# Cross attention on one core: the loads of values cut differently, products of two half-steps issued together, and the order of work between column steps changed

**Profiler page.** The page is one execution under the profiler, slowest core; times in us unless marked ns, Lnnn a source line. Parts: engine busy times, 40 slices in busy tenths (PEclk is TensorE's granted clock), DMA queues, the critical chain, the costliest instruction groups (busy, mean ns, idle before and its releaser), DMA issues.

```text
span 549.9 us, 10712 instructions
## 1 busy us (share of the span) xinstructions
PE 436.1 (79%) x4320; PEld 274.2 (50%) x4320; DVE 190.1 (35%) x324; ACT 206.7 (38%) x429; POOL 125.1 (23%) x129
## 2 busy tenths in 40 slices
PE   5799999993969883988298839984799587787955
PEld 2797787651644542555154526452546354453423
DVE  0122522202444442455144424443435344341111
ACT  2333323213444452255134622543154414435630
POOL 0313320001003510243022401250035003304242
PEclk9999999996988986999699977998699969899998
DMA  8989593342368581638254645376254744314131
GB/s 306 313 162 150 86 156 145 110 153 68 100 108 118 150 162 42 162 114 176 60 102 152 181 80 85 123 200 103 61 143 131 124 77 132 121 49 160 40 131 70
DMA packets 64740, 70.18 MB, mean 128 GB/s; under 512 B 26634, under 2 KB 52906, under 8 KB 64554
## 3 DMA queue, kind: packets, MB, share of 16 engines
q1 hardware_dynamic: 48740, 47.61, 39.5%
q10 hardware_dynamic: 15952, 21.90, 13.2%
HBM read 24.91 MB, written 10.16 MB: 64 GB/s over the span
## 4 chain that ended last, share of the span: by engine, by line
PE 57%; DMA 11%; DVE 11%; ACT 9%; ACTq 6%; issue 4%; POOL 1%; DVEq 0%; SPq 0%
PE PJ L534 10%; DMA kpack<-kp 10%; DVE m_neg L847 6%; PE SQ L459 6%; PE ST L486 5%; PE PJ L328 5%; PE ST L490 3%; PE NZ L504 3%; PE NU L405 3%; PE NZ L405 3%; PE NU L514 3%; ACT space L716 3%; ACT space L714 3%; DVE space L863 3%; PE ST L362 2%
## 5 line engine op out<-in xcount | busy, mean ns | idle before, releaser
L707 ACT ACTIVATE space<-ST 120x512 f32<-120x512 f32 x160 | 86.4, 592 | 137.8 <-PE ST L490 137.7
L847 DVE TENSOR_REDUCE m_neg<-SQ 128x8 f32<-128x616 f32 (+1 forms) x160 | 97.5, 651 | 97.5 <-PE SQ L463 97.5
L459 PE MATMUL SQ<-kpack,qpack 96*128 96x120 bf16 x640 | 57.8, 226 | 75.2 <-DMA kpack<-kp 51.0
L459 PEld LDWEIGHTS SQ<-kpack,qpack 96*128 96x128 bf16 x640 | 44.6, 102 | 103.5 <-DMA kpack<-kp 54.4
L534 PE MATMUL PJ<-wout_sb,space 64*128 64x320 f32 x320 | 57.2, 509 | 7.0 <-POOL space L950 6.0
L863 DVE TENSOR_TENSOR space<-NU,space 128x512 f32<-128x512 f32 x40 | 27.7, 692 | 92.1 <-ACT space L716 92.1
L514 PE MATMUL NU<-space,v_sb 120*32 120x256 f32 x640 | 50.5, 388 | 9.5 <-DVE space L863 9.5
L486 PE MATMUL ST<-qpack,kpack 101*120 101x256 bf16 x320 | 53.9, 293 | 2.7 <-issue 1.8
L504 PE MATMUL NZ<-space,cfs 120*32 120x256 f32 x640 | 52.2, 398 | 3.7 <-ACT space L714 3.6
L939 POOL TENSOR_TENSOR sem_low<-sem_rest,sem_mid 128x512 bf16<-128x512 f32 x8 | 9.2, 1155 | 183.8 <-ACT sem_mid L696 183.8
L534 PEld LDWEIGHTS PJ<-wout_sb,space 64*128 64x128 f32 x320 | 35.3, 224 | 26.0 <-issue 10.8
(11 more groups left out here) (63 smaller groups left out, 489.8 us busy)
## 6 DMA issues: line engine op xcount, KB each, us to landing
qpack<-q SPq DMA_DIRECT2D x96, 128.0 KB, 4.8
space<-space SPq DMA_DIRECT2D x32, 256.0 KB, 4.6
kpack<-kp SPq DMA_DIRECT2D x96, 60.0 KB, 2.7
xT_sb<-xT ACTq DMA_DIRECT2D x7, 768.0 KB, 4.9
space<-xr SPq DMA_DIRECT2D x8, 640.0 KB, 4.2
out<-space SPq DMA_DIRECT2D x8, 640.0 KB, 4.4
v_sb<-vt_d ACTq DMA_DIRECT2D x16, 192.5 KB
qpack<-q SPq DMA_DIRECT2D x96, 32.0 KB, 2.6
```

What stands on the lines that cost most here:

```text
L459: pe.matmul(SQ[j][:, LH * i:LH * i + TOK], qpack[p % 2][0:R_QK, h0 + i, cols], kpack[p % 2][0:R_QK, h0 + i, TOK * u:TOK * (u + 1)], start= ...
L707: act.activation(pt[s % 2][u], ST[u][0:TOK, :], ACT.Exp).then_inc(exped, 1)
L847: done = dve.tensor_reduce(there, b[:, :, :, t0:t1], AX_X, ALU.max, negate=True)
```

**Old kernel.**

| what | before |
|---|---|
| time, median of 3 runs (lowest to highest) | 553.94 us (551.46 to 557.03) |
| profiled execution: its time, its span | 551.7 us, 549.9 us |
| granted TensorE clock, mean over the span | 0.916 |
| TensorE busy | 436.1 us (79%) |
| ScalarE busy | 206.7 us (38%) |
| VectorE busy | 190.1 us (35%) |
| GpSimd busy | 125.1 us (23%) |
| DMA moved | 70.18 MB, mean 128 GB/s |
| chain that ended last, by engine | PE 57%, DMA 11%, DVE 11%, ACT 9%, ACTq 6% |

**Reference program.**

```python
# hidden_states (16, 256, 320), encoder_hidden_states (16, 120, 512), 20 heads of 16
text, ip = encoder_hidden_states[:, :77], encoder_hidden_states[:, 77:]
q = hidden_states @ Wq
k_text, v_text = text @ Wk, text @ Wv            # split into heads: k_h, v_h
ip_k, ip_v = ip @ Wk_ip, ip @ Wv_ip              # split into heads: ip_k_h, ip_v_h
probs = softmax(q_h @ k_h.T * scale)             # per head, over 77 tokens
text_out = probs @ v_h
scores = q_h @ ip_k_h.T * scale                  # per head, over 43 tokens
text_probs = softmax(q @ k_text.T * scale)       # over all channels at once
sem = (text_probs @ text) @ ip.T * scale
ip_probs = softmax(scores + 0.5 * sem) * spatial_mask
ip_out = ip_probs @ ip_v_h
out = (text_out + ip_out) @ Wout + bout + hidden_states
```

**Patch.** The values of a pair are loaded by five DMAs of 77, 77, 48, 32 and 11 rows in place of four of 77, 43, 77 and 43 (the 48 hold five rows more than are used). Both half-steps' value products are issued together, denominators first, and the exponentials have four pairs of buffers in place of two; `hs` has two in place of one. The order of the loops is changed on all engines: a step holds at most one other piece of work, then `rows`, then `columns`; the transposed maxima go into an SQ bank at the end of the iteration; the first half of the projection stands at step 4 and the second half at the end. Waits and their counts follow. The diff, cut; for ScalarE, VectorE and GpSimd the loops are shown as they are after:

```diff
-        pt = [[space[0:TOK, Q2 * (2 * i + u):Q2 * (2 * i + u + 1)] for u in range(2)] for i in range(2)]
-        at = 4 * Q2
+        pt = [[space[0:TOK, Q2 * (2 * i + u):Q2 * (2 * i + u + 1)] for u in range(2)] for i in range(4)]
+        at = 8 * Q2
...
-        hs = space[:, at:at + 5 * S].rearrange("p (b q) -> p b q", b=5)
-        at += 5 * S
+        hs = [space[:, at + 5 * S * i:at + 5 * S * (i + 1)].rearrange("p (b q) -> p b q", b=5) for i in range(2)]
+        at += 10 * S
...
-        v_sb = [[sb(f"v_sb{i}{u}", [TOK, 2 * C], F32) for u in range(2)] for i in range(2)]
+        v_sb = [[sb(f"v_sb{i}{u}", [P, 2 * C], F32) for u in range(2)] for i in range(2)]
...
-            def pack_queries(p, c):
+            def pack_queries(p, c, slots=range(SLOTS)):
                 need(sp, q_low, 3 * p + c + 1)
-                for s in range(SLOTS):
+                for s in slots:
...
             def iteration(i):
                 cur, old, fin, nxt = kinds(i)
-                if fin:
-                    regroup(i - 2, 1)
                 if cur:
                     need(sp, st_mm, 20 * (i - 1))
-                    pack_queries(i, 2)
-                    semantic_row(i)
+                    pack_queries(i, 2, range(0, 3))
                 if fin:
                     regroup(i - 2, 2)
+                if cur:
+                    pack_queries(i, 2, range(3, SLOTS))
+                    semantic_row(i)
...
+                if old:
+                    regroup(i - 1, 1)
                 if cur:
                     maxima_rows(i)
...
-                need(pe, mT_done, p - 1)
...
             def text_logits(p):
 
                 need(pe, q_rs, 3 * p + 3)
-                need(pe, q_low, 3 * p + 3)
+                need(pe, q_low, 3 * p + 2)
...
+                need(pe, q_low, 3 * p + 3)
...
-            def text_probs_T(p):
+            def text_probs_T(p, fin):
                 need(pe, l_normed, p + 1)
+                need(pe, o_done, TILES * (p - 3) + 1 if fin else 0)
...
-            def semantic(p):
+            def semantic(p, fin):
                 need(pe, pT_done, p + 1)
+                need(pe, o_done, TILES * (p - 3) + 2 if fin else 0)
...
                     need(pe, s_pack, p + 1)
+                    need(pe, mT_done, p)
...
-            def maxima_T(p, fin, nxt):
+            def maxima_T(p):
                 need(pe, m_split, p + 1)
-                need(pe, o_done, TILES * (p - 2) + 3 if fin else 0)
-                need(pe, pT_done, p + 2 if nxt else 0)
                 for t in range(TILES):
-                    mm = pe.transpose(PJ[0].bitcast(BF16)[0:4 * H, P * t:P * (t + 1)],
+                    mm = pe.transpose(SQ[0].bitcast(BF16)[0:4 * H, P * t:P * (t + 1)],
                                       m_parts[:, t].rearrange("p a k h -> p (a k h)"), ident_b)
...
+            def value_products(p, m):
+
+                n = 5 * p + m
+                need(pe, exped, 20 * p + 4 * m + 4)
+                need(pe, ln_done, n)
+                for b in range(2):
+                    for u in range(2):
+                        for j in range(2):
+                            g = 2 * u + j
+                            mm = pe.matmul(NZ[32 * g:32 * (g + 1), S * b:S * (b + 1)], ones[u],
+                                           pt[(2 * m + b) % 4][u][:, S * j:S * (j + 1)],
+                                           start=(b == 0), stop=True, skip_group_check=True)
                 mm.then_inc(z_mm, 1)
-                if s == 0:
-                    need(pe, d_v[p % 2], 64 * (p // 2 + 1))
-                if b == 0:
-                    need(pe, nu_done, 5 * p + m)
-                for u in range(2):
-                    for j in range(2):
-                        g, h = 2 * u + j, 2 * s + j
-                        mm = pe.matmul(NU[32 * g:32 * (g + 1), at],
-                                       v_sb[p % 2][u][:, 2 * D * h:2 * D * (h + 1)],
-                                       pt[s % 2][u][:, S * j:S * (j + 1)],
-                                       start=(b == 0), stop=True, skip_group_check=True)
+                if m == 0:
+                    need(pe, d_v[p % 2], 80 * (p // 2 + 1))
+                need(pe, nu_done, n)
+                for b in range(2):
+                    for u in range(2):
+                        for j in range(2):
+                            g, h = 2 * u + j, 4 * m + 2 * b + j
+                            mm = pe.matmul(NU[32 * g:32 * (g + 1), S * b:S * (b + 1)],
+                                           v_sb[p % 2][u][0:TOK, 2 * D * h:2 * D * (h + 1)],
+                                           pt[(2 * m + b) % 4][u][:, S * j:S * (j + 1)],
+                                           start=(b == 0), stop=True, skip_group_check=True)
                 mm.then_inc(pv_mm, 1)
...
-            def project(p, t, nxt):
+            def project(p, t):
 
                 if t == 0:
                     need(pe, hs_done, 3 * p + 3)
                     need(pe, d_wout, 16)
+                    need(pe, l_exped, min(p + 4, PAIRS))
+                    need(pe, pT_done, min(p + 3, PAIRS))
+                    need(pe, s_rest, min(p + 3, PAIRS))
+                    need(pe, o_done, TILES * p)
+                else:
                     need(pe, pT_done, min(p + 4, PAIRS))
                     need(pe, s_rest, min(p + 4, PAIRS))
-                    need(pe, mT_done, min(p + 2, PAIRS))
-                    need(pe, o_done, TILES * p)
-                else:
                     need(pe, o_done, TILES * p + 2)
...
+                if fin:
+                    value_products(i - 2, 4)
+                if nxt:
+                    queries(i + 1)
                 for s in range(STEPS):
-                    if s == 0:
-                        if nxt:
-                            queries(i + 1)
-                        if fin:
-                            value_products(i - 2, 8)
-                            value_products(i - 2, 9)
-                    if cur and s == 9:
-                        maxima_T(i, fin, nxt)
-                    if cur and s in ROWS_BEFORE:
-                        rows(i, ROWS_BEFORE[s])
+                    if nxt and s == 1:
+                        queries_last(i + 1)
+                    if nxt and s == 2:
+                        text_logits(i + 1)
+                    if fin and s == 4:
+                        project(i - 2, 0)
+                    if nxt and s == 6:
+                        text_probs_T(i + 1, fin)
+                    if nxt and s == 8:
+                        semantic(i + 1, fin)
+                    if old and s in (3, 5, 7, 9):
+                        value_products(i - 1, (s - 3) // 2)
+                    if cur:
+                        rows(i, s)
                     if old:
                         columns(i - 1, s)
-                    if nxt and s == 1:
-                        queries_last(i + 1)
                     if i == 0:
                         for item in FILL[s]:
                             filler(item)
-                    if nxt and s == L_AT:
-                        text_logits(i + 1)
-                    if cur and s in ROWS_AFTER:
-                        rows(i, ROWS_AFTER[s])
-                    if fin and s in PROJECT_AT:
-                        project(i - 2, PROJECT_AT.index(s), nxt)
-                    if old and 0 < s < 9:
-                        value_products(i - 1, s - 1)
-                    if nxt and s == T_AT:
-                        text_probs_T(i + 1)
-                    if nxt and s == S_AT:
-                        semantic(i + 1)
+                if fin:
+                    project(i - 2, 1)
+                if cur:
+                    maxima_T(i)
...
             def load_values(p):
-                need(act, pv_mm, STEPS * (p - 1))
-                for u in range(2):
-                    b = 2 * p + u
-                    act.dma_start(v_sb[p % 2][u][TEXT[u][0]:TEXT[u][1], :], vt_d[T * b:T * (b + 1)]).then_inc(d_v[p % 2], 16)
-                    act.dma_start(v_sb[p % 2][u][IP[u][0]:IP[u][1], :], vi_d[N * b:N * (b + 1)]).then_inc(d_v[p % 2], 16)
+
+                need(act, pv_mm, 5 * (p - 1))
+                b, there = 2 * p, v_sb[p % 2]
+                act.dma_start(there[0][0:T, :], vt_d[T * b:T * (b + 1)]).then_inc(d_v[p % 2], 16)
+                act.dma_start(there[1][N:TOK, :], vt_d[T * (b + 1):T * (b + 2)]).then_inc(d_v[p % 2], 16)
+                act.dma_start(there[0][T:T + 48, :], vi_d[N * b:N * b + 48]).then_inc(d_v[p % 2], 16)
+                act.dma_start(there[1][0:32, :], vi_d[N * (b + 1):N * (b + 1) + 32]).then_inc(d_v[p % 2], 16)
+                act.dma_start(there[1][32:N, :], vi_d[N * (b + 1) + 32:N * (b + 2)]).then_inc(d_v[p % 2], 16)
...
             def softmax_exp(p, s):
-                need(act, pv_mm, STEPS * p + s - 1)
+                need(act, pv_mm, 5 * p + s // 2 - 1)
                 for u in range(2):
```

(163 more changed lines are left out.)

**Predicted.** TensorE was taken as the limit, except in once-per-iteration waits for packed keys. Savings of 51 + 22 + 9.5 + 14.9 = 97 us off 551.7 gave 454; about 12 us of new waits made 466 us, range 448 to 496.

**After the run.** Faster: a run takes 12.7% less time than it did.

| what | before | after |
|---|---|---|
| time, median | 553.37 us (4 runs, 551.46 to 557.03) | 483.51 us (4 runs, 480.8 to 485.52) |
| ratio, 95% interval | | 0.8728 (0.8663 to 0.8793) |
| profiled execution: span | 549.9 us | 482.4 us |
| mean granted TensorE clock | 0.916 | 0.943 |
| TensorE busy | 436.1 us | 426.8 us |

A forecast was written before the change was run, and what follows sets the result against it.

The forecast's parts named there:

- The main cause: TensorE's seven waits for packed keys, 51.0 us, come from the 43-row value loads' tail; pieces of 48, 32 and 11 remove it.
- The other order and the joined products: Work between all column steps hides row maxima, 14.9 us; joined half-steps with four buffers remove most of VectorE's 9.5 us.
- New waits, put at 12 us: New waits after the reordering, about 12 us against the gain, by estimate under 2 us per iteration.
- the three reasons named: Queries closely follow the last output addition, maxima's rows queue behind a regroup, and the same bytes move in shorter iterations.
- The lower clock, put at 22 us: TensorE returns from the key wait at a lower clock, costing 3.2 us per iteration, 22 us in seven; this goes.
- the waits that go: TensorE's waits for packed keys, 51 us, VectorE's normalisation, 9.5 us, and row maxima, 14.9 us, disappear.
- The other side: All transfers compete, so key waits and lower clock stay; about 563 us. Slower by over 1% had chance 0.03.

**Why the prediction was right, and where its terms were off.**

The forecast was faster, 466 us in a range of 448 to 496; measured were 483.5 us, from 553.4. Direction and range held. The step that carried most of the sum held only in part, and three other terms were off in both directions, so that the time came out nearer than they did.

- **The main cause.** Once per iteration TensorE waited for the packed keys of the last four heads, 51.0 us in all, and after the change not at all. The prediction read this wait as the tail of two value loads of 43 rows, which stand ahead of the last key pieces in ScalarE's queue, and said that splitting them takes all of it away. The tail is shown: the rows of one pair's values moved over 17.7 to 19.3 us before (10.8 in the last pair), at the end with one packet in flight at a time, and over 3.2 to 6.0 us after. The split loads alone left 21.7 us of the wait and took the kernel from 554.5 to 522.2 us. The rest was a second cause in the same wait that the prediction passed over: the last key piece was issued only when TensorE was about to need it. Issuing these pieces one step earlier as well brought the wait to 3.8 us and the kernel to 503.6 us. So of the 70 us gained, roughly 30 are the split loads in the old order, 20 the earlier key pieces and 20 all else (by the ratios to the kernel before, measured beside each: 5.4%, 4.1% and 3.3%).
- **The two are not independent.** With the 43-row loads put back into the new order the kernel took 544.0 us, with 48.8 us of waits for keys: there the earlier issue of the keys took nothing off this wait. Seen from the new kernel the split loads are worth 60 us, and the time of all else in it depends on them.
- **The other order and the joined products.** The prediction said that other work between all column steps hides the row maxima, 14.9 us, and that value products issued together let VectorE finish in time, 9.5 us. From the kernel with split loads and earlier keys (503.6 us) to the changed one (483.5) the waits for maxima went from 19.2 to 1.8 us, for VectorE's numerators from 9.3 to none, for ScalarE's denominators from 8.5 to none: 35 us of waits for a gain of 20 us. Joined products, four buffers and order were not run apart, so their shares stay open.
- **New waits, put at 12 us.** They are about 29 us: 14.2 at the projection moved to step 4, 8.9 more at the first column step, and 5 to 6 for exponentials and the query remainder. The first was not among the three reasons named. ScalarE issues six DMAs, 2.9 us, right before the text exponentials, and the projection may not start before these have read their banks. With those loads moved behind the exponentials the wait vanished, but 18.2 us of waits for keys came, at no gain. The column step is where the prediction expected a wait, for the maxima's rows behind a regroup.
- **The lower clock, put at 22 us.** In the wait of 9.30 us before 328.92 TensorE's granted clock fell to 0.50, the lower of its two levels (1.2 of 2.4 GHz), and it was still there in the first 2.6 us of work. The prediction took the 3.2 us that this cost in one iteration, an output projection of 4.97 us against 2.96 and the step ahead of it, seven times. The trace of before has it in five: the projection took 4.5 to 5.0 us in four iterations and 3.8 in one, with the steps ahead 13.8 us in all; behind the last wait, of 2.24 us, nothing was slow, and in the first iteration there is no projection yet. And it did not go with the old wait: in the changed kernel four projections of step 4 take 4.5 to 5.7 us behind their shorter waits, so that all projections together took 57.2 us before and 56.9 after; in two of the kernels in which no such wait stood ahead of them they took 49.4 and 49.8. TensorE's whole busy time fell by 9.3 us, not 22.
- **The sum.** The waits of before that went are those for keys, maxima, numerators and denominators, 51.0 + 22.3 + 9.5 + 3.6 = 86.4 us; about 29 came anew, and 9.3 us of busy time went: 67, and the span fell by 549.9 - 482.4 = 67.5. The prediction had 75.4 for the waits that go, 12 for new ones and 22 for the clock, 85 in all. New waits 17 us above their term and the clock 13 below its own, less 11 more from the old waits, make the miss of 18 us in the sum. That the last of the three ran the other way is luck: the denominators were not in the prediction, and of the 9.2 us of one early wait for maxima it had counted nothing.
- **The other side** said that the keys are late because all transfers compete. With split loads and earlier issue almost no wait for keys is left, at the same bytes, so competition of all transfers was not the cause of the old wait; what competed was the other queue's packets on the one engine of the tail. Competition does seem to set what comes next, which no run isolates: with the bulk loads behind everything (477.4 us) the first column step waits 22.2 us.

**What to carry to other kernels.**

Look for a stretch in which a transfer is late while the DMA rate is that of one engine, here 24 GB/s, and check the row counts of the loads ahead of it: here 43 rows kept a load on one engine, and 48, or 32 and 11, did not. What needs a share of that engine is late with it, on both queues. A wait for a DMA can have two causes at once, a slow queue and a late issue; take them away one at a time before the whole wait is put on one. And a DMA issue on a computing engine costs that engine's time: before a block of issues is placed, see which result of the same engine the critical engine needs next.

**What the runs showed of the hardware.**

- One DMA engine moved about 24 GB/s for the last 7 us of the wait in the kernel before, one packet at a time and packets of both queues in turn, while nothing else moved. Value rows of 2,560 bytes took 0.10 us each there; the 240 rows of one pair moved over 18.2 us, because the other queue's packets stood between them, and 245 rows in split loads over 3.2 us.
- Issuing those loads behind the keys did not free the other queue: a packed-query transfer took 13.5 us to land where 4.4 us was the median.
- A DMA issue kept ScalarE from its next instruction for 0.35 to 0.62 us; six of them stood for 2.9 us ahead of the text exponentials, and with them moved behind, the wait that had come of it was gone.
- In the changed kernel a wait of 2.4 to 3.8 us was followed by a slow projection (4.5 to 5.7 us) in four of five iterations, and in one, behind 2.51 us, not. With no wait ahead, when the loads stood behind the exponentials or behind the keys, they took 2.96 us.
